# The first pair in whole f32 through the spectral steps, with a new order of all steps

### What does this kernel compute?

```python
# x, ctx: (16, 64, 512) f32; H = 8 heads; topk = int(2 * ln 64) = 8
def autocorrelation(Q, K, V):                    # per head, along the 64 positions
    corr = ifft(fft(q) * conj(fft(k))).real
    w, idx = top_k(corr, 8); w = softmax(w)
    out = sum_i w[i] * V[min(idx[i] + pos, L - 1)]
x = x + tanh(g_xattn) * autocorrelation(layernorm(x), ctx, ctx)
h = silu(layernorm(x) @ W_gate.T) * (layernorm(x) @ W_up.T)      # M = 1792, f16 weights
x = x + tanh(g_ffn) * (h @ W_down.T)
```

### What does the change do?

For pair 0, the keys, queries, correlation products, weights and mixed products are no longer split: the matmuls take them in f32, against an f32 copy of the tables (consts32, a new load). So the steps k_hi, k_lo, q_hi, q_lo, p_hi, p_lo, w_lo, m_hi and m_lo of pair 0 are gone (w_hi copies to an f32 tile). The f32 tables and pair 0's ctx are loaded third to fourth on SyncE's queue; the ctx load leaves ScalarE's queue. ORDER is new for all pairs. The layer-norm output xn has one buffer in place of two. Branches for BY_DMA are added but the tuple is empty.

```diff
-stats1:0 rstd1:0 k_hi:0 k_lo:0 q_norm:0 q_hi:0 kspec:0 q_lo:0 k_hi:1 stats1:1 kcopy:0 qspec:0 k_lo:1 kcopy:0.1
-prod:0 rstd1:1 kspec:1 prod:0.1 p_hi:0 vspec:0 q_norm:1 p_hi:0.1 p_lo:0 kcopy:1 p_lo:0.1 kcopy:1.1 lags:0
-lags:0.1 q_hi:1 max:0 vspec:1 vcopy:0 q_lo:1 match:0 vcopy:0.1 vcopy:1 max:0.1 vcopy:1.1 match:0.1 exp:0
-qspec:1 k_hi:2 sum:0 exp:0.1 gates:0 prod:1 sum:0.1 p_hi:1 prod:1.1 p_lo:1 scale:0 p_hi:1.1 scale:0.1 p_lo:1.1
-stats1:2 wt:0 w_hi:0 scales:0 k_lo:2 lags:1 w_lo:0 rstd1:2 max:1 wspec:0 wspec:0.1 mix_prod:0 mix_prod:0.1
-m_hi:0 mix_prod:0.2 m_hi:0.1 m_lo:0 match:1 m_hi:0.2 m_lo:0.2 mix_prod:0.3 exp:1 kspec:2 m_lo:0.1 mix:0
-m_hi:0.3 kcopy:2 mix:0.1 m_lo:0.3 kcopy:2.1 q_norm:2 mix:0.2 vspec:2 q_hi:2 residual:0 q_lo:2 vcopy:2
-vcopy:2.1 sum:1 rstd2:0 qspec:2 scale:1 xn:0 prod:2 xt:0 wt:1 prod:2.1 x_hi:0 p_hi:2 x_lo:0 w_hi:1 p_lo:2
-stats1:3 gate:0 p_hi:2.1 w_lo:1 k_hi:3 p_lo:2.1 stats1:4 wspec:1 tanh:0 k_lo:3 up:0 mix_prod:1 silu:0 rstd1:3
...
+stats1:0 rstd1:0 kspec:0 q_norm:0 kcopy:0 stats1:1 kcopy:0.1 qspec:0 k_hi:1 vspec:0 rstd1:1 prod:0 prod:0.1
+k_lo:1 lags:0 vcopy:0 vcopy:0.1 max:0 kspec:1 q_norm:1 lags:0.1 kcopy:1 match:0 kcopy:1.1 q_hi:1 vspec:1
+stats1:2 gates:0 q_lo:1 vcopy:1 max:0.1 vcopy:1.1 match:0.1 rstd1:2 k_hi:2 qspec:1 exp:0 k_lo:2 prod:1
+prod:1.1 p_hi:1 sum:0 p_hi:1.1 p_lo:1 scale:0 exp:0.1 q_norm:2 p_lo:1.1 sum:0.1 lags:1 scale:0.1 wt:0 max:1
+w_hi:0 match:1 wspec:0 wspec:0.1 mix_prod:0 exp:1 kspec:2 mix_prod:0.1 mix_prod:0.2 kcopy:2 mix:0 q_hi:2
+mix_prod:0.3 kcopy:2.1 scales:0 q_lo:2 mix:0.1 sum:1 vspec:2 residual:0 scale:1 wt:1 stats1:3 rstd2:0 w_hi:1
+vcopy:2 rstd1:3 xn:0 vcopy:2.1 w_lo:1 xt:0 qspec:2 x_hi:0 wspec:1 x_lo:0 prod:2 gate:0 mix_prod:1 p_hi:2
...
-ON_VECTOR = (("m_lo", 0, 1), ("m_lo", 0, 3), ("p_lo", 0, 1), ("q_lo", 0, 0), ("scale", 0, 0), ("scale", 0, 1),)
+ON_VECTOR = (("scale", 0, 0), ("scale", 0, 1),)
...
+WHOLE = {"k": (0,), "q": (0,), "p": (0,), "w": (0,), "m": (0,)}
+BY_DMA = ()
...
             load(x_sb, xv, 0, 1, x_loaded[0])
-            sp.dma_start(consts[:, 0:FIRST], table[:, 0:FIRST]).then_inc(first_loaded, 16)
+            sp.dma_start(consts32[:, 0:WHOLE_FIRST], table32[:, 0:WHOLE_FIRST]).then_inc(whole_first, 16)
+            load(ctx_sb, cv, 0, 1, ctx_loaded[0])
+            sp.dma_start(consts32[:, WHOLE_FIRST:WHOLE_CONSTS], table32[:, WHOLE_FIRST:WHOLE_CONSTS])\
+              .then_inc(whole_loaded, 16)
             load(x_sb, xv, 1, 2, x_loaded[1])
             load(ctx_sb, cv, 1, 2, ctx_loaded[1])
-            sp.dma_start(consts[:, FIRST:CONSTS], table[:, FIRST:CONSTS]).then_inc(forward_loaded, 16)
+            sp.dma_start(consts[:, :], table).then_inc(consts_loaded, 16)
...
-            act.dma_start(ctx_sb[:, 0:1, :], ctx.rearrange("(n p) d -> p n d", p=P)[:, 0:1, :])\
-               .then_inc(ctx_loaded[0], 16)
...
+            def transform32(banks, name, data):
+
+                for b in range(2):
+                    last = nc.tensor.matmul(psum[:, banks[b], :], consts32[rows(b), forward32(name)], data[rows(b), :],
+                                            start=True, stop=True)
+                return last
...
+                    if whole("q", p):
+                        pe.wait_ge(whole_first, 16)
+                        pe.wait_ge(q_ready, p + 1)
+                        last = transform32(banks, "even", normed[:, e, :])
...
+                            if whole("p", p):
+                                last = nc.tensor.matmul(o, prod[:, e, b, c * P:(c + 1) * P],
+                                                        consts32[:, WHOLE_LAG0:WHOLE_LAG0 + L], start=True, stop=True)
+                                continue
...
+                if step == "mix" and whole("m", p):
+                    pe.wait_ge(mixed_done, 4 * p + 2 * n + 2)
...
+                    for b in range(2):
+                        last = nc.tensor.matmul(psum[rows(b), mix_bank(p), :], mix_matrix32(n), mixed[:, e, 2 * n + b, :],
+                                                start=n == 0, stop=n == 1)
```

More of the change, by code:

```diff
@@ L69, with whole_table @@
 CONSTS = MIX0 + 4 * L
+WHOLE_FIRST = 2 * P
+WHOLE_LAG0 = len(FORWARD) * P
+WHOLE_MIX0 = WHOLE_LAG0 + L
+WHOLE_CONSTS = WHOLE_MIX0 + 2 * L
+def whole_table():
+    even, even_kv, odd, odd_v, lags, mix_even, mix_odd = spectral_matrices()
+    forward = [np.vstack([m, m]) for m in (even_kv, even, odd_v, odd)]
+    return np.hstack(forward + [lags, mix_even, mix_odd]).astype(np.float32)
 def constant_table():
@@ L103 @@
-m_hi:0 mix_prod:0.2 m_hi:0.1 m_lo:0 match:1 m_hi:0.2 m_lo:0.2 mix_prod:0.3 exp:1 kspec:2 m_lo:0.1 mix:0
-m_hi:0.3 kcopy:2 mix:0.1 m_lo:0.3 kcopy:2.1 q_norm:2 mix:0.2 vspec:2 q_hi:2 residual:0 q_lo:2 vcopy:2
-vcopy:2.1 sum:1 rstd2:0 qspec:2 scale:1 xn:0 prod:2 xt:0 wt:1 prod:2.1 x_hi:0 p_hi:2 x_lo:0 w_hi:1 p_lo:2
-stats1:3 gate:0 p_hi:2.1 w_lo:1 k_hi:3 p_lo:2.1 stats1:4 wspec:1 tanh:0 k_lo:3 up:0 mix_prod:1 silu:0 rstd1:3
-m_hi:1 mix_prod:1.1 lags:2 rstd1:4 hid:0 m_hi:1.1 wspec:1.1 m_lo:1 q_norm:3 gate:0.1 mix_prod:1.2 q_hi:3
@@ L108 @@
[L108 to L147, removed]
@@ new lines @@
+prod:1.1 p_hi:1 sum:0 p_hi:1.1 p_lo:1 scale:0 exp:0.1 q_norm:2 p_lo:1.1 sum:0.1 lags:1 scale:0.1 wt:0 max:1
+w_hi:0 match:1 wspec:0 wspec:0.1 mix_prod:0 exp:1 kspec:2 mix_prod:0.1 mix_prod:0.2 kcopy:2 mix:0 q_hi:2
+mix_prod:0.3 kcopy:2.1 scales:0 q_lo:2 mix:0.1 sum:1 vspec:2 residual:0 scale:1 wt:1 stats1:3 rstd2:0 w_hi:1
+vcopy:2 rstd1:3 xn:0 vcopy:2.1 w_lo:1 xt:0 qspec:2 x_hi:0 wspec:1 x_lo:0 prod:2 gate:0 mix_prod:1 p_hi:2
+prod:2.1 up:0 mix_prod:1.1 tanh:0 q_norm:3 m_hi:1 k_hi:3 m_lo:1 silu:0 wspec:1.1 p_hi:2.1 stats1:4 gate:0.1
@@ new lines @@
+m_hi:1.1 p_lo:2 mix_prod:1.2 hid:0 p_lo:2.1 up:0.1 tanh:0.1 k_lo:3 h_hi:0 silu:0.1 m_hi:1.2 mix_prod:1.3
+lags:2 rstd1:4 hid:0.1 gate:0.2 m_lo:1.1 max:2 h_hi:0.1 m_hi:1.3 m_lo:1.2 match:2 q_hi:3 up:0.2 tanh:0.2
+h_lo:0 k_hi:4 gate:0.3 m_lo:1.3 silu:0.2 mix:1 tanh:0.3 hid:0.2 mix:1.1 q_lo:3 kspec:3 h_lo:0.1 mix:1.2
+kcopy:3 up:0.3 residual:1 kcopy:3.1 exp:2 vspec:3 down:0 sum:2 rstd2:1 vcopy:3 vcopy:3.1 silu:0.3 scale:2
+h_hi:0.2 xn:1 qspec:3 hid:0.3 k_lo:4 xt:1 prod:3 down:0.1 x_hi:1 h_lo:0.2 prod:3.1 p_hi:3 x_lo:1 p_hi:3.1
@@ new lines @@
+p_lo:3 q_norm:4 wt:2 gate:1 w_hi:2 p_lo:3.1 q_hi:4 w_lo:2 h_hi:0.3 stats1:5 wspec:2 lags:3 mix_prod:2 down:0.2
+m_hi:2 max:3 tanh:1 m_lo:2 mix_prod:2.1 up:1 match:3 h_lo:0.3 m_hi:2.1 q_lo:4 down:0.3 rstd1:5 wspec:2.1 out:0
+exp:3 m_lo:2.1 kspec:4 silu:1 store:0 k_hi:5 gate:1.1 mix_prod:2.2 kcopy:4 mix_prod:2.3 m_hi:2.2 sum:3
+kcopy:4.1 m_lo:2.2 up:1.1 m_hi:2.3 hid:1 tanh:1.1 m_lo:2.3 stats1:6 vspec:4 silu:1.1 scale:3 mix:2 vcopy:4
+mix:2.1 vcopy:4.1 mix:2.2 h_hi:1 qspec:4 residual:2 gate:1.2 hid:1.1 rstd2:2 h_hi:1.1 wt:3 h_lo:1 xn:2 up:1.2
@@ new lines @@
+tanh:1.2 w_hi:3 silu:1.2 h_lo:1.1 prod:4 xt:2 hid:1.2 gate:1.3 x_hi:2 prod:4.1 p_hi:4 up:1.3 x_lo:2 p_hi:4.1
+p_lo:4 w_lo:3 down:1 k_hi:6 tanh:1.3 p_lo:4.1 h_hi:1.2 wspec:3 h_lo:1.2 down:1.1 mix_prod:3 mix_prod:3.1
+m_hi:3 silu:1.3 m_hi:3.1 m_lo:3 wspec:3.1 hid:1.3 h_hi:1.3 lags:4 mix_prod:3.2 h_lo:1.3 down:1.2 m_hi:3.2
+max:4 m_lo:3.1 q_norm:5 k_lo:5 down:1.3 mix_prod:3.3 gate:2 rstd1:6 match:4 m_hi:3.3 m_lo:3.2 up:2 tanh:2
+m_lo:3.3 out:1 exp:4 k_lo:6 silu:2 store:1 mix:3 mix:3.1 mix:3.2 kspec:5 residual:3 gate:2.1 kcopy:5 kcopy:5.1
@@ new lines @@
+sum:4 up:2.1 stats1:7 scale:4 tanh:2.1 hid:2 rstd2:3 wt:4 gate:2.2 xn:3 w_hi:4 h_hi:2 silu:2.1 q_hi:5 hid:2.1
+vspec:5 q_lo:5 w_lo:4 xt:3 vcopy:5 up:2.2 h_lo:2 x_hi:3 tanh:2.2 x_lo:3 vcopy:5.1 silu:2.2 wspec:4 h_hi:2.1
+hid:2.2 qspec:5 h_lo:2.1 mix_prod:4 h_hi:2.2 gate:2.3 prod:5 h_lo:2.2 down:2 mix_prod:4.1 p_hi:5 prod:5.1
+m_hi:4 p_lo:5 m_hi:4.1 wspec:4.1 tanh:2.3 p_hi:5.1 up:2.3 mix_prod:4.2 p_lo:5.1 mix_prod:4.3 down:2.1 silu:2.3
+m_lo:4 hid:2.3 q_norm:6 h_hi:2.3 lags:5 m_hi:4.2 m_lo:4.1 down:2.2 q_hi:6 max:5 m_hi:4.3 m_lo:4.2 k_hi:7
@@ new lines @@
+match:5 gate:3 m_lo:4.3 h_lo:2.3 mix:4 tanh:3 q_lo:6 mix:4.1 exp:5 mix:4.2 kspec:6 residual:4 down:2.3 kcopy:6
+kcopy:6.1 up:3 sum:5 rstd2:4 scale:5 xn:4 vspec:6 out:2 rstd1:7 wt:5 vcopy:6 silu:3 store:2 xt:4 w_hi:5
+gate:3.1 vcopy:6.1 w_lo:5 x_hi:4 x_lo:4 qspec:6 tanh:3.1 wspec:5 prod:6 up:3.1 hid:3 p_hi:6 silu:3.1 h_hi:3
+p_lo:6 prod:6.1 gate:3.2 h_lo:3 mix_prod:5 p_hi:6.1 hid:3.1 p_lo:6.1 mix_prod:5.1 h_hi:3.1 up:3.2 q_norm:7
+m_hi:5 tanh:3.2 m_lo:5 silu:3.2 wspec:5.1 h_lo:3.1 hid:3.2 gate:3.3 h_hi:3.2 lags:6 m_hi:5.1 h_lo:3.2 up:3.3
@@ new lines @@
+max:6 tanh:3.3 down:3 m_lo:5.1 mix_prod:5.2 mix_prod:5.3 m_hi:5.2 down:3.1 silu:3.3 m_hi:5.3 m_lo:5.2 hid:3.3
+match:6 h_hi:3.3 m_lo:5.3 down:3.2 k_lo:7 exp:6 mix:5 h_lo:3.3 mix:5.1 mix:5.2 kspec:7 residual:5 down:3.3
+kcopy:7 gate:4 sum:6 out:3 scale:6 up:4 store:3 tanh:4 rstd2:5 silu:4 wt:6 hid:4 gate:4.1 w_hi:6 xn:5 w_lo:6
+xt:5 up:4.1 x_hi:5 q_hi:7 tanh:4.1 q_lo:7 gate:4.2 kcopy:7.1 silu:4.1 h_hi:4 x_lo:5 h_lo:4 vspec:7 tanh:4.2
+wspec:6 vcopy:7 up:4.2 vcopy:7.1 mix_prod:6 mix_prod:6.1 m_hi:6 hid:4.1 qspec:7 silu:4.2 h_hi:4.1 wspec:6.1
```

(157 more changed lines are left out.)

106 lines of the change are left out of this document (68 added, 38 removed).

### Where does the old version spend its time?

The page is one execution under the profiler, slowest core; times in us unless marked ns, Lnnn a source line. Parts: engine busy times, 40 slices in busy tenths (PEclk is TensorE's granted clock), DMA queues, the critical chain, the costliest instruction groups (busy, mean ns, idle before and its releaser), DMA issues.

```text
span 241.2 us, 6322 instructions
## 1 busy us (share of the span) xinstructions
PE 216.8 (90%) x2608; PEld 149.7 (62%) x2608; DVE 161.8 (67%) x437; ACT 102.4 (42%) x197; POOL 122.4 (51%) x136
## 2 busy tenths in 40 slices
...
DMA packets 4507, 12.61 MB, mean 52 GB/s; under 512 B 640, under 2 KB 1024, under 8 KB 4096
## 3 DMA queue, kind: packets, MB, share of 16 engines
...
## 4 chain that ended last, share of the span: by engine, by line
PE 84%; DVE 10%; POOL 2%; DMA 1%; issue 1%; ACT 1%; POOLq 0%
PE psum L634 42%; PE psum L747 20%; PE psum L625 11%; PE psum L711 6%; PE psum L719 2%; DMA x_sb<-x 1%; PE psum L685 1%; DVE probs L540 1%; DVE xn L592 1%; DVE probs L556 1%; DVE raw_stats L497 1%; PE psum L671 1%; DVE prod L522 1%; POOL rstd L374 1%; PE psum L673 1%
## 5 line engine op out<-in xcount | busy, mean ns | idle before, releaser
L634 PE MATMUL psum<-xt_hi,wg 128*128 128x128 f16 x448 | 54.6, 221 | 0.6 <-DVE xt_lo L596 0.6
L634 PE MATMUL psum<-xt_lo,wg 128*128 128x128 f16 x448 | 54.3, 221 | 0.0
L634 PE MATMUL psum<-xt_hi,wu 128*128 128x128 f16 x448 | 53.5, 219 | 0.0
L634 PE MATMUL psum<-xt_lo,wu 128*128 128x128 f16 x448 | 53.5, 219 | 0.0
L634 PEld LDWEIGHTS psum<-xt_hi,wg 128*128 128x128 f16 x448 | 43.7, 99 | 9.9 <-issue 8.4
L409 POOL TENSOR_TENSOR hid_lo<-hid,hid_hi 128x512 f16<-128x512 f32 (+1 forms) x32 | 33.4, 1046 | 30.4 <-ACT hid_hi L491 30.4
L634 PEld LDWEIGHTS psum<-xt_hi,wu 128*128 128x128 f16 x448 | 43.7, 98 | 3.0 <-issue 2.5
L402 POOL TENSOR_TENSOR mixed_lo<-mixed,mixed_hi 128x512 f16<-128x512 f32 x30 | 35.0, 1175 | 18.9 <-ACT mixed_hi L474 18.7
L634 PEld LDWEIGHTS psum<-xt_lo,wg 128*128 128x128 f16 x448 | 44.3, 99 | 0.1
L634 PEld LDWEIGHTS psum<-xt_lo,wu 128*128 128x128 f16 x448 | 43.8, 98 | 0.5
L747 PE MATMUL psum<-wd,hid_hi 128*128 128x512 f16 x112 | 42.5, 380 | 0.0
...
## 6 DMA issues: line engine op xcount, KB each, us to landing
...
```

The lines of the kernel that those rows point to most:

```text
L634: last = nc.tensor.matmul(psum[:, bank, a * P:(a + 1) * P], w[:, k, m * P:(m + 1) * P], xt[:, e, k, :], start=(k == 0 and part == 0), stop ...
```

### How fast was the old version?

| what | value |
|---|---|
| time, median of 3 runs | 243.51 us (242.82 to 243.72) |
| profiled execution, its own time / its span | 243.05 / 241.2 us |
| busy in the span: PE, DVE, ACT, POOL | 216.8, 161.8, 102.4, 122.4 us |
| first matmul of kspec:0 / of qspec:0 | 7.41 / 8.99 us |
| first matmul of gate:0 | 41.51 us |

### Faster or slower?

Faster: a run takes 3.3% less time than it did.

The changed kernel takes 235.15 us (median of 4 runs, 234.63 to 235.59) against 243.16 us before, a ratio of 0.9674 with a 95% interval of 0.9633 to 0.9715. The profiled execution's span went from 241.2 to 233.7 us, 7.5 us less, and this is what the two traces can be asked about.

What follows compares the result with a forecast made beforehand. TensorE, busy 196.35 of 199.00 us from the first gate matmul, was taken to set the end; gate:0 about 3.3 us earlier plus a few tenths from wspec:1, 3.5 us off in all, gave 240.0 us, range 237.8 to 242.6.

Steps and rivals of the forecast that it cites:

- the stretch behind gate:0: TensorE from the first gate matmul on: work nearly unchanged, a few tenths of a us less through wspec:1 running earlier.
- The start of gate:0: First gate matmul, at 41.5 us before: forecast to start about 3.3 us earlier.
- the mix ended: End of pair 0's mix: forecast near 31.6 us instead of 34.94, with no split following mix_prod:0.
- Pair 0's softmax was scaled: Pair 0's chain: scaling to end near 21.8 us instead of 22.3, with q_norm:1 and stats1:2 (about 1.5 us) ahead.
- wspec started: Transform of pair 0's weights: forecast to start 1.3 us earlier without w_lo.
- the residual, the norm and the transposes: Steps between pair 0's mix and gate:0: forecast to cost what they did.
- the wspec:1 that was to run in a wait: Pair 1's transform, to run in TensorE's wait ahead of gate:0, for a few tenths of a us more gain.
- The reason given for it: Pair 0's chain ahead of gate:0: copies and low parts go, TensorE's work stays nearly unchanged, so latency goes.
- The strongest way to the other side: Transforms' two f32 matmuls don't overlap: seven chain steps cost about 1.2 us more each, about 246 us; slower had 0.09.
- the 1.2 to 1.7 us that was estimated from the f32 transposes: An f32 transform at low clock, from four f32 transposes in 0.66 us, some three times an f16 matmul each.

### Why was the prediction wrong?

The prediction was 240.0 us, 237.8 to 242.6, which is 3.5 us less than the kernel before. It took 235.15, some 8 us less. The direction was right, and the size was less than half of what came. The prediction held that the feed-forward stretch of TensorE would start about 3.3 us earlier, because pair 0's high and low copies leave the chain ahead of it, and that the stretch itself would give a few tenths.

**Main cause, as measured.** Two parts, whose gains add up to the whole. Ahead of gate:0, whole f32 for pair 0 together with an order in which VectorE does pair 1's match (the marking of its top eight) before pair 0's mix_prod: with whole f32, the new order up to gate:0 and the old one behind it the kernel took 237.88 us, some 5 us less than before. Behind gate:0, an order in which TensorE changes less often between matmuls on the full array (gate, up, down, lags, transposes) and on half of it (transforms on 64 rows, mix on 64 columns): with the splits and the old order up to gate:0, and the new order behind it, it took 240.46 us, some 2.5 us less than before.

**The step that failed: the stretch behind gate:0.** The prediction let it shrink by a few tenths and gave the new order there no term of its own; the stretch went from 196.08 to 192.05 us. TensorE's steps change shape 55 times behind gate:0 instead of 81. A change costs about 0.106 us: 128 changes added by 64 small half-height matmuls cost 13.57 us more than 64 full-height ones. The Trainium skill, in "TensorEngine Tiling (Array Packing)", section "Key Properties", says that a change of the tiling mode drains TensorE. The gap in the trace fits that, though no run here tells a drain from another cost of the change. At 0.106 us each, 26 changes fewer make 2.8 us of the 4.03. The two kernels that cross the orders at gate:0 bear this out: behind it, the new order has 24 changes fewer in each, and took 2.41 and 2.60 us less. Some 0.65 us more is the first half of wspec:1, three passes of 0.215 us, which now runs ahead of gate:0; the prediction had seen this one, as its few tenths. About 0.6 us is the clock: before, the first gate matmuls start at 41.51 us and run at the low clock for nearly 2 us; after, they do so for some 0.7 us. These last two are worked out from the traces and were not run alone.

**The start of gate:0: right as a number, in part by luck.** It came at 38.04 us where 38.2 was forecast, and the mix ended at 31.3 where 31.6 was. Inside, steps missed and cancelled. Pair 0's softmax was scaled by 23.1 us rather than 21.8, pair 1's lags stood ahead of the transposes of its weights until 23.3 us, and wspec started at 25.15 us, no earlier than before (24.90), where 1.3 us earlier was forecast. The f32 mix then ran at the full clock, at 0.85 us for a pair of 512 columns, half of what the low clock costs. Behind the mix, the residual, the norm and the transposes were to cost what they did. The last low copy of the norm's output ended 5.4 us after the mix instead of 6.5, at 36.67 us, but TensorE was still at qspec:2 and the first half of wspec:1, at the low clock, until 38.04. So the wspec:1 that was to run in a wait held gate:0 up. In three other runs with the same steps up to gate:0 and other matmuls behind it, it came at 37.32 to 37.62 us.

**The reason given for it: only half of one.** The prediction said that the copies' latency simply goes. With whole f32 and the old order everywhere, gate:0 started at 42.19 us and the time was as before (ratio 1.0007): match:1 held up VectorE in the middle of pair 0's mix_prod, TensorE waited, its clock fell to half, and the four-pass f32 mix took 3.63 us where the f16 one had taken 2.72. With match:1 moved ahead of mix_prod, into the time in which VectorE waits for wspec, gate:0 started at 36.92 us and the kernel took 0.977 of before. The same move with the splits kept gave no change that the runs show (0.9981, 0.9957 to 1.0005). The gain ahead of gate:0 is thus an interaction of the two parts, and this one move reproduces it: the other changes of order ahead of gate:0 added nothing that these runs show.

**The strongest way to the other side** was that the two f32 matmuls of a transform might not overlap. They do: qspec:0 in f32 starts at 7.36 us and the next transform at 9.07, 1.71 us for the pair, where one f16 pass of both halves took 0.42 in the kernel before (0.215 at the full clock). That is four times a pass, at the upper end of the 1.2 to 1.7 us that was estimated from the f32 transposes. The Trainium skill, in "FP8 and Floating Point Precision", section "TensorE Precision Notes", gives true f32 four passes. The rows agree. The reading behind that estimate was off: the 0.66 us of four transposes has the start of the first and the tail of the last in it, and their starts lie 0.11 us apart at the full clock, two f16 matmuls and not three. The sum of this rival was off too: seven steps of 1.2 us on 240.0 us make 248.4 and not 246.

What stays open: how the gain ahead of gate:0 divides between the shorter wait and the clock. With whole f32 and match:1 moved, gate:0 came 4.6 us earlier than before, and its first 32 matmuls, at the full clock, took 0.9 us less; how much of the 4.6 us is the clock can't be told, as both change together in every run here. That the wait for match:1 is what lowered the clock is not shown either.
